# The expert gate in pairs of chunks, and three of thirteen key positions multiplied on GpSimd

**Profile.** The page is one execution under the profiler, slowest core; times in us unless marked ns, Lnnn a source line. Parts: engine busy times, 40 slices in busy tenths (PEclk is TensorE's granted clock), DMA queues, the critical chain, the costliest instruction groups (busy, mean ns, idle before and its releaser), DMA issues.

```text
span 852.9 us, 17353 instructions
## 1 busy us (share of the span) xinstructions
PE 654.3 (77%) x5064; PEld 419.5 (49%) x5065; DVE 674.2 (79%) x1442; ACT 406.9 (48%) x915; POOL 498.5 (58%) x488
## 2 busy tenths in 40 slices
PE   7956578889888888889888786309999999999200
PEld 3533124555345543545345444306878778788200
DVE  4567677999888998899889978417888888888266
ACT  3477224433443344423443222306777777777243
POOL 6388132286657765586647766743777677777400
PEclk9985689999999999899989989659999999999755
DMA  6544000000000000000000014153333232331398
GB/s 185 148 141 142 25 1 1 1 23 12 18 26 27 16 14 23 26 23 14 16 26 26 19 58 182 47 122 79 91 92 86 86 91 87 88 94 51 88 263 233
DMA packets 79302, 59.44 MB, mean 70 GB/s; under 512 B 8638, under 2 KB 73767, under 8 KB 78736
## 3 DMA queue, kind: packets, MB, share of 16 engines
q1 hardware_dynamic: 66800, 41.15, 17.3%
q0 software_dynamic: 10848, 16.81, 6.2%
q10 hardware_dynamic: 1600, 0.81, 0.5%
HBM read 31.80 MB, written 28.30 MB: 70 GB/s over the span
## 4 chain that ended last, share of the span: by engine, by line
PE 41%; DVE 35%; issue 7%; ACT 7%; SPq 4%; DMA 3%; POOL 2%; DVEq 0%; POOLq 0%; ACTq 0%
DVE qk L1261 12%; DVE chan L1300 11%; PE banks L883 4%; PE banks L881 4%; PE banks L867 4%; PE banks L885 3%; PE banks L869 3%; PE banks L868 3%; PE banks L713 3%; PE banks L756 3%; PE banks L757 2%; SPq L505 2%; PE banks L857 2%; DVE banks L1286 2%; DVE banks L1277 2%
## 5 line engine op out<-in xcount | busy, mean ns | idle before, releaser
L622 POOL TENSOR_TENSOR chan<-chan 128x504 f32<-128x504 f32 (+1 forms) x96 | 153.0, 1615 | 154.0 <-DVE chan L1300 151.5
L637 POOL DMA_INDIRECT results<-pool_mem,ids x147 | 154.9, 1054 | 80.4 <-issue 46.6
L1300 DVE TENSOR_TENSOR chan<-banks,v 128x819 f32<-128x819 f32 x128 | 127.3, 1005 | 28.4 <-PE banks L757 27.6
L1261 DVE TENSOR_TENSOR qk<-banks,k 128x3276 f32<-128x3276 f32 x32 | 113.8, 3559 | 6.3 <-ACT banks L1033 6.3
L756 PE MATMUL banks<-p_hi,head_expand 128*128 128x504 f16 (+1 forms) x256 | 95.9, 376 | 23.4 <-DVE chan L1300 10.8
L1128 ACT ACTIVATE chan<-banks,cols 128x384 f32<-128x384 f32 x196 | 103.8, 581 | 18.4 <-issue 8.9
L610 POOL DMA_INDIRECT slots<-xrow,idx x96 | 95.0, 989 | 29.3 <-issue 25.6
L1516 DVE SCALAR_TENSOR_TENSOR chan<-chan 128x384 f16<-128x384 f32 x196 | 105.1, 557 | 4.7 <-ACT chan L1135 0.9
L881 PE MATMUL banks<-qk,chan 128*128 x588 | 102.6, 219 | 1.0 <-DVE chan L1516 0.8
L883 PE MATMUL banks<-qk,chan 128*128 x588 | 102.2, 219 | 0.0
L885 PE MATMUL banks<-qk,chan 128*128 x588 | 102.0, 219 | 0.0
(11 more groups left out here) (210 smaller groups left out, 1368.4 us busy)
## 6 DMA issues: line engine op xcount, KB each, us to landing
pool_mem<-slots SPq DMA_DIRECT2D x49, 198.0 KB
qk<-results SPq DMA_DIRECT2D x32, 252.0 KB
pool_mem<-in_L_ffn_W_dram SPq DMA_DIRECT2D x16, 256.0 KB, 3.0
w_halves<-pool_mem SPq DMA_DIRECT2D x32, 128.0 KB, 2.1
out_dram<-tokens SPq DMA_DIRECT2D x16, 252.0 KB
qk<-in_x_dram SPq DMA_DIRECT2D x15, 256.0 KB, 3.5
qk<-w_halves SPq DMA_DIRECT2D x1, 3072.0 KB, 11.8
results<-pool_mem,ids POOLq DMA_INDIRECT x147
```

Of the source, the lines that this page charges most:

```text
L622: G.tensor_tensor(into, into, more, ALU.add).then_inc(s_add, 1)
L637: pool.indirect_dma_start(out=results, out_offset=bass.IndirectOffsetOnAxis(ap=ids[(u - 2) % 4][:, k:k + 1], axis=0), in_=ys[u % 2][:, k, ...
L1261: V.tensor_tensor(view(qk[par], C, L * b, [CT, KS], [1, L]), view(banks, C, 512 + L * b, [0, KS], [1, L]), view(k[par], C, LP * b, [1, KS] ...
L1300: V.tensor_tensor(view(pv, C, SUB * g, [CT, KS], [1, SUB]), by_key(4 + 2 * (g % 2)), view(v[par], C, LP * b + SUB * t, [1, KS], [1, SUB]), ...
```

**Starting point.**

| Quantity | Value |
|---|---|
| Median of three runs | 860.34 us |
| Profiled execution, its span | 854.7 us, 852.9 us |
| VectorE (DVE) busy | 674.2 us, 79% |
| TensorE (PE) busy | 654.3 us, 77% |
| GpSimd (POOL) busy | 498.5 us, 58% |
| ScalarE (ACT) busy | 406.9 us, 48% |
| Key products, L1261 | 32 instructions, 113.8 us, 3559 ns each |
| Value products, L1300 | 128 instructions, 127.3 us, 1005 ns each |

**Reference program.**

```
h = tokenizer(x)                    # windows of 5 frames, ReLU, normalised per channel; 32 x 252 tokens of 128
q, k, v = split(layernorm(h) @ qkv_w + qkv_b)     # 16 heads of 8, q scaled
attn = softmax(q . k[13 neighbours] + rpb)
h = h + (attn @ v[13 neighbours]) @ proj_w + proj_b
xf = layernorm(h)                                 # 8064 tokens
probs = softmax(xf @ Wg + bg)                     # 8 experts
top_idx = top_k(probs, 2)
out = h + sum over the two experts e of probs[e] * (gelu(xf @ W1[e] + b1[e]) @ W2[e] + b2[e])
```

**Patch.** The gate's small VectorE instructions run once for two chunks on tiles twice as wide (the last two chunks alone); only the addition of the bias stays in each chunk. The ranks on TensorE, the slot steps and the gate's exponential follow the pairs. `send` runs in step c for chunk c-3 instead of c-2, but for the last two chunks, since the first chunk of a pair gets its slots only with the second. ScalarE copies the scaled queries from PSUM to SBUF, and GpSimd multiplies them by the last three key positions of both batch rows at the beginning of its step; VectorE multiplies the other ten. `scores` and `values` wait for both.

```diff
+JP = 3
+GATED = [(c, c + 1) for c in range(0, NC - 2, 2)] + [(NC - 2,), (NC - 1,)]
+GATE_OF = {c: i for i, cs in enumerate(GATED) for c in cs}
+ENDS_WITH = {cs[-1]: i for i, cs in enumerate(GATED)}
+GTILES = 2 * TPC
...
+        q_copy = sb("q_copy", [C, CT])
...
-        lg = sb("lg", [TT, TPC, NE])
+        lg = sb("lg", [TT, GTILES, NE])
...
-                pool.wait_ge(s_slot, SLS * g + SLS)
+                i = GATE_OF[g]
+                at = TPC * (g - GATED[i][0])
+                pool.wait_ge(s_slot, SLS * i + SLS)
...
+            def last_products(c, par):
+
+                pool.wait_ge(s_q_copy, c + 1)
+                pool.wait_ge(s_k, c + 1)
+                wait(pool, s_score, c - 1)
+                for b in range(CB):
+                    ins = G.tensor_tensor(view(qk[par], C, CT * (KS - JP) + L * b, [CT, JP], [1, L]),
+                                          view(q_copy, C, L * b, [0, JP], [1, L]),
+                                          view(k[par], C, LP * b + KS - JP, [1, JP], [1, L]), ALU.mult)
+                ins.then_inc(s_qk_last, 1)
+
             def attention(c, par, inside):
+                if inside(2):
+                    last_products(c + 2, par)
                 if inside(0):
                     add_up(c)
-                if inside(-2):
+                if inside(-3) and c - 3 < NC - 2:
+                    send(c - 3)
+                if inside(-2) and c - 2 >= NC - 2:
                     send(c - 2)
...
             def values(n):
 
                 pe.wait_ge(s_qk, CB * n + CB)
+                pe.wait_ge(s_qk_last, n + 1)
...
             def scores(n):
 
                 pe.wait_ge(s_qk, CB * n + CB)
+                pe.wait_ge(s_qk_last, n + 1)
                 wait(pe, s_sc, SMS * n)
-                wait(pe, s_slot, SLS * (n - 3) + 1)
+                wait(pe, s_slot, SLS * (sum(cs[-1] <= n - 3 for cs in GATED) - 1) + 1)
...
             def attention(c, par, inside):
                 def between():
-                    if inside(-2):
-                        ranks(c - 2)
+                    if c - 2 in ENDS_WITH:
+                        ranks(ENDS_WITH[c - 2])
...
+            def copy_queries(n):
+                act.wait_ge(s_q, n + 1)
+                wait(act, s_qk_last, n)
+                nc.scalar.copy(q_copy[:, :], bank[1][:, 0:CT]).then_inc(s_q_copy, 1)
...
             def products(c, par, b):
                 if b == 0:
-                    dve.wait_ge(s_q, c + 1)
+                    dve.wait_ge(s_q_copy, c + 1)
                     dve.wait_ge(s_k, c + 1)
                     wait(dve, s_score, c - 1)
-                V.tensor_tensor(view(qk[par], C, L * b, [CT, KS], [1, L]),
-                                view(banks, C, 512 + L * b, [0, KS], [1, L]),
-                                view(k[par], C, LP * b, [1, KS], [1, L]), ALU.mult).then_inc(s_qk, 1)
+                V.tensor_tensor(view(qk[par], C, L * b, [CT, KS - JP], [1, L]),
+                                view(banks, C, 512 + L * b, [0, KS - JP], [1, L]),
+                                view(k[par], C, LP * b, [1, KS - JP], [1, L]), ALU.mult).then_inc(s_qk, 1)
...
+            def gate_less_max(i):
+                n = tiles_of(i)
+                dve.wait_ge(s_lgb, GATED[i][-1] + 1)
+                V.tensor_reduce(gm[:, 0:n], lg[:, 0:n, :], AX.X, ALU.max).then_inc(s_g, 1)
...
             def attention(c, par, inside):
                 def slots_between(g):
-                    if inside(-2) and 2 <= g:
-                        slot_step(c - 2, g - 2)
+                    if c - 2 in ENDS_WITH and 2 <= g:
+                        slot_step(ENDS_WITH[c - 2], g - 2)
...
+                gated = ENDS_WITH.get(c - 1)
                 if inside(-1):
-                    gate_read(c - 1)
+                    gate_bias(c - 1)
+                if gated is not None:
+                    gate_less_max(gated)
                 if inside(1):
                     softmax_sum(c + 1)
-                if inside(-1):
-                    gate_sum(c - 1)
-                    gate_reciprocal(c - 1)
-                    gate_probabilities(c - 1)
+                if gated is not None:
+                    gate_sum(gated)
+                    gate_reciprocal(gated)
+                    gate_probabilities(gated)
```

More of the change, by code:

```diff
@@ L161, in tower @@
                 [view(pool_mem, TT, 4 * FF + j * TPC * ROW, [ROW, TPC], [1, ROW])] for j in range(TOP)]
-        lg = sb("lg", [TT, TPC, NE])
[L163 to L171, removed]
+        lg = sb("lg", [TT, GTILES, NE])
+        pr = sb("pr", [TT, GTILES, NE])
+        hot = sb("hot", [TT, TOP, GTILES, NE])
+        hit = sb("hit", [TT, TOP, GTILES, NE])
+        slot = sb("slot", [TT, GTILES, NE])
+        pos = sb("pos", [TT, TOP, GTILES])
+        idx = [sb(f"idx{i}", [TT, TOP, GTILES], I32) for i in range(4)]
+        gm = sb("gm", [TT, GTILES])
+        gs = sb("gs", [TT, GTILES])
+        chosen = sb("chosen", [TT, GTILES, NE], F16)
         counted = sb("counted", [TT, NE], F16)
@@ L257, in tower @@
         s_qk = sem("s_qk")
+        s_q_copy = sem("s_q_copy")
+        s_qk_last = sem("s_qk_last")
         s_score = sem("s_score")
@@ L284, in tower @@
         s_lg = sem("s_lg")
+        s_lgb = sem("s_lgb")
         s_rank = sem("s_rank")
@@ L373, in earlier_sent, with group_sent, tiles_of @@
                 eng.wait_ge(s_scat[g % 4], ROUTES * (g // 4))
+        def group_sent(eng, i):
+            for c in GATED[i]:
+                eng.wait_ge(s_scat[c % 4], ROUTES * (c // 4 + 1))
+        def tiles_of(i):
+            return TPC * len(GATED[i])
         def tile_rows(t, c):
@@ L388, in tower @@
         RANKS = 320
-        GS = 16
+        GS = 15
         SLS = 6
@@ L610, in send @@
                         pool.indirect_dma_start(
-                            out=slots, out_offset=bass.IndirectOffsetOnAxis(ap=idx[buf][:, j, t:t + 1], axis=0),
+                            out=slots, out_offset=bass.IndirectOffsetOnAxis(ap=idx[i % 4][:, j, at + t:at + t + 1], axis=0),
                             in_=xrow[j][buf][:, t, :], in_offset=None).then_inc(s_scat[buf], 16)
@@ L717, in keys @@
                 pe.wait_ge(s_xnT, n + 1)
-                wait(pe, s_g, GS * (n - 4) + 1)
+                wait(pe, s_lgb, n - 3)
                 nc.tensor.matmul(bank[0][:, 0:CT], qkv_sb[:, C:2 * C], xnT[n % 2][:, :], start=True, stop=True
@@ L777, in gate_transposes @@
                 pe.wait_ge(s_xnT, min(g + 5, NC))
-                wait(pe, s_g, GS * (g - 1) + 1)
+                wait(pe, s_lgb, g)
                 for t in range(TPC):
@@ L789, in gate_logits, with ranks @@
                 ins.then_inc(s_lg, 1)
[L791 to L800, removed]
+            def ranks(i):
+                n = tiles_of(i)
+                pe.wait_ge(s_g, GS * i + GS)
+                wait(pe, s_slot, SLS * i)
+                pe.wait_ge(s_sc, SMS * min(GATED[i][-1] + 3, NC))
+                r = bank[3][0:TT, RANKS:RANKS + n * NE].rearrange("p (t e) -> p t e", t=n)
+                nc.tensor.matmul(r, before[:, :], chosen[:, 0:n, :], start=True, stop=False)
+                for t in range(1, n):
+                    nc.tensor.matmul(r[:, t:n, :], ones16[:, :], chosen[:, 0:n - t, :], start=False, stop=False)
+                nc.tensor.matmul(r, ones16[:, :], view(counted, TT, 0, [0, n], [1, NE]), start=False, stop=True
                                  ).then_inc(s_rank, 1)
@@ L844, in _ @@
             over_chunks(attention)
-            pe.wait_ge(s_slot, SLS * NC)
+            pe.wait_ge(s_slot, SLS * len(GATED))
             nc.tensor.matmul(bank[3][0:TT, 0:NE], ones16[:, :], counted[:, :], start=True, stop=True
@@ L1046, in keep_keys @@
                 wait(act, s_qk, CB * (n - 1))
+                wait(act, s_qk_last, n - 1)
                 padded(k[n % 2], 0, qkv_b_c[:, 1:2]).then_inc(s_k, 1)
@@ L1052, in keep_values, with gate_exponentials @@
                 padded(v[n % 2], 1, qkv_b_c[:, 2:3]).then_inc(s_v, 1)
-            def gate_exponentials(g):
-                act.wait_ge(s_g, GS * g + 3)
-                nc.scalar.activation(pr[:, :, :], lg[:, :, :], ACT.Exp).then_inc(s_gexp, 1)
+            def gate_exponentials(i):
+                n = tiles_of(i)
+                act.wait_ge(s_g, GS * i + 2)
+                nc.scalar.activation(pr[:, 0:n, :], lg[:, 0:n, :], ACT.Exp).then_inc(s_gexp, 1)
             def attention(c, par, inside):
@@ L1060, in attention @@
                     keep_queries(c + 2)
+                    copy_queries(c + 2)
                 if inside(-1):
@@ L1068, in attention @@
                     exponentials(c + 1)
-                if inside(-1):
-                    gate_exponentials(c - 1)
+                if c - 1 in ENDS_WITH:
+                    gate_exponentials(ENDS_WITH[c - 1])
                 if inside(1):
@@ L1321, in residual_shift, with per_tile, gate_bias @@
                                        ).then_inc(s_gnmr, 1)
```

(99 more changed lines are left out.)

**Outcome.** Faster: a run takes 2.7% less time than it did.

The changed kernel takes 836.07 us (median; 834.53 to 838.43) against 860.15 us: a ratio of 0.973, with a 95% interval of 0.9705 to 0.9756. That is 24 us faster.

The account below looks back on a forecast made before the run. VectorE was taken to pace attention at 27.30 us a chunk. 20 us gained over 14 chunks plus 2 in the start, less 7 at the end, gave 845 us, range 835 to 857, against 860.15 before.

Parts of the forecast that it names:

- VectorE paces the chunk, and about 1.4 us of it go: Attention stage: VectorE sets the 27.30 us between chunks' first value products; shorter key products and gate save 1.4 us on average.
- 0.82 was forecast: Key products on VectorE: the second product of a chunk, cut from 13 to 10 positions, gains 0.82 us.
- a new wait: Softmax maximum: VectorE, arriving about 1 to 2 us earlier, waits for TensorE; 0.3 to 0.5 us of first product and slot steps kept.
- The step of the forecast that was mis-sized: Attention chunks: 1.4 us a chunk on average makes 20 us over 14 chunks.
- The end costs 7 us: End of attention: four chunks of sends remain, not three; 10.6 us more sending less about 3.5 slack delays experts' first load.
- GpSimd has room: GpSimd in attention: with about 3.6 us of products added it needs some 24.3 us a chunk, under the new 25.9.
- Gated and other chunks: Attention chunks: those with gate work gain about 1.1 us, those without it 1.7, as every second chunk drops the gate instructions.
- 2 us in the start: Start of attention: the change gains 2 us there, on top of the 20 us over the chunks.

**Why the prediction was right, and what it missed.**

The main cause of the 24 us is the pair of key products on VectorE, cut from 13 to 10 positions. With the key products alone changed (three positions on GpSimd, the gate for each chunk as before) the kernel took 834.24 us, a ratio of 0.9718; with the pairing of the gate alone 858.52 us, 0.9996; with both 836.07 us, 0.973. The gain has two halves. About 12 us are what the forecast reckoned with, a shorter way through VectorE less a longer end; 15 were forecast. About 12 more come from TensorE's clock, for which the forecast had no term: with spare matmuls that hold the clock, the kernel before took 841.51 us and the changed one 829.91, only 11.6 us apart, taking it that the spare matmuls cost nothing themselves.

- **VectorE paces the chunk, and about 1.4 us of it go: right, 1.22 measured with the clock held.** With spare matmuls that keep the clock at 1.00 in every version, a chunk takes 25.97 us in the kernel before, 24.93 with the key products alone, 25.58 with the pairs alone and 24.75 with both. The product itself went from 3559 to 2772 ns, 0.79 us (0.82 was forecast), and of the first of the two most was lost, as forecast, to a new wait: the softmax maximum, which had started 0.25 us after the last score matmul, now waits 0.64 or 1.41 us for it. VectorE's busy time fell by more than the chunk, from 24.9 to 21.5 us a chunk with the clock held or not; the rest went into waits, for TensorE above all.
- **The clock of TensorE was missed.** At the beginning of a chunk TensorE sat idle for 2.71 us while ScalarE brought the keys to SBUF. In 10 of 13 chunks the queries behind that ran wholly or in part at 1.2 GHz, up to 2.02 us instead of 1.08, and the first value product came 3.24 us behind their start, as a rule, instead of 1.90. The change takes time out of VectorE's path but little out of TensorE's, so the idle time shrinks to 1.15 or 1.74 us, and the clock falls there in 6 of 13. A chunk became 1.85 us shorter as the kernels run and 1.22 with the clock held, so 0.63 us of it, a third, came through the clock. The step of the forecast that was mis-sized is this sum over the chunks: 20 us were forecast, 25.3 measured on the traces, of which 15 times 1.22, 18.3 us, is the path and the other 7 the clock. Filling the idle time of the kernel before with matmuls that nobody reads took it to 841.51 us (ratio 0.9802).
- **The end costs 7 us: right, 6.94 measured.** The sends run a chunk later, so 32 of them, four chunks' worth, are left when the last addition is done, where 24 were. The load of the experts' first block came 40.05 us after that addition before, and 46.99 us after it now. With the pairs alone the chunks gained 7.0 us and the end took 7.0 back, which is why that half of the change is worth nothing by itself as the kernel runs.
- **GpSimd has room: right, narrowly.** Its two products took 3.4 us a chunk (3.6 forecast), and its idle time ahead of the additions fell from 154.0 to 19.5 us. TensorE's projection waited 1.8 us in all for the additions, before and after, so they did not set the pace. The value products on VectorE stayed at 1005 and 1006 ns, so GpSimd's work did not slow them.
- **Gated and other chunks: right in size, wrong in make-up.** The forecast had a chunk with all gate work, which gains 1.1 us, and one with none, which gains 1.7. In truth the maximum and the picks of a pair come in one step and its slot steps in the next. With the clock held the first kind takes 24.94 us, 1.03 less than before, and the second 24.55, 1.42 less. The picks do not all lie in slack any more either: in their chunk the first value product follows them with no idle time.
- **2 us in the start: not seen.** The first value product came at 115.49 us instead of 116.12, 0.6 us earlier, and with either half of the change alone it came later than before (116.66 and 118.36).

On the traces the whole sum is 25.3 us from the first value product to the last addition (417.6 to 392.3), 0.6 ahead of it, 1.1 in the experts' part (279.1 to 278.0), less 6.9 at the end: 20.1 us of span. The other 4 us of the measured 24 lie between executions: the traced one of the kernel before took 854.7 us, 5.5 below its median, and that of the changed kernel 834.5, 1.5 below its own. In 13 executions of the kernel before, the time goes with the granted clock over the whole kernel, from 854.13 us at 0.890 to 862.35 at 0.880 (0.888 in the traced one), so these 4 us are probably the clock too; that is not shown, since no other execution was traced. The gain through the clock was luck for the forecast: without it the change would have come out near 848 us (860.15 less 11.6), also in the range of 835 to 857, and with it the time lies 1 us inside the lower end.

That the clock falls where TensorE sits idle and stays up under work agrees with the Trainium skill, TensorE: Matmul & The Clock Gate, Part 1, which calls it a gate whose default is throttled, so that "activity releases the throttle"; the 0.50 behind 2.71 and 0.52 us of idle time and the 1.00 with the spare matmuls agree.

The Trainium skill, SBUF — State Buffer, section "SBUF: two separate sides", says that VectorE and GpSimd block one another where a VectorE instruction has two inputs in SBUF and GpSimd reads SBUF too. VectorE's key and value products read one operand from PSUM, and they were not blocked (the value products took 1005 and 1006 ns). One small slot step of the gate, the addition to the slot counter, has both inputs in SBUF and falls among GpSimd's additions, and there the trace shows the blocking. In the kernel before:

```profile
337.41 1.26 POOL L622 TENSOR_TENSOR chan<-chan 128x504 f32<-128x504 f32 x1
...
338.08 0.60 DVE L1411 TENSOR_TENSOR counted<-counted,fresh 126x8 f16<-126x8 f16 x1
...
542.68 0.15 DVE L1411 TENSOR_TENSOR counted<-counted,fresh 126x8 f16<-126x8 f16 x1
```

Beside GpSimd's additions it took 0.59 to 0.60 us and ended, in each of 14 chunks, 0.02 us behind the end of one of them (here 338.68 behind 338.67); in the last two chunks, where GpSimd only sends, it took 0.15 us. The pairing runs this step half as often. How much of the pairs' 0.39 us a chunk that is, no run shows.

**What to carry to other kernels.**

Before a step is costed, look at the granted clock of TensorE where its idle time ends: if a matmul on the path shows two durations, shortening another engine's part can also buy back the clock, and spare matmuls in the idle time measure how much. When two steps are merged into one for a pair, count what the later half now leaves undone at the end of the stage: here the merging gained 7 us and its later sends cost the same 7. When work goes to GpSimd, look at which VectorE instructions beside it have both inputs in SBUF: here such a step waited until GpSimd's addition had ended, and the products with one operand in PSUM did not. Try the halves of a change alone, since a half that gains nothing hides behind one that does.

**What the runs showed of the hardware that was not expected.**

Idle time of 2.71 us once a chunk, with 0.52 us more behind the transposes, was enough for TensorE's granted clock to fall to 0.50 in 10 of 13 chunks, and eight spare matmuls of 128 columns in it held it at 1.00 from 140 to 430 us, worth 2% of the kernel. The idle time alone does not tell whether the clock falls: in the changed kernel two chunks with the same 1.15 us ahead of the transposes and 0.54 us ahead of the queries had query pairs of 1.08 us (at 316.52) and 1.76 us (at 366.02). What decides between them stays open.
